# Eight deferred groups of output scatters instead of 17, and destination rows of both attention levels read by slot

## The diff under test

Level 1 no longer gathers destination rows. Level 0 multiplies each of its output rows with 1 at the head of a run and 0 elsewhere, in four pieces (the scale is a column of `head`), before it stores them. Level 1 loads the 512 rows of a group with one plain load of SP (`dl`), PE turns them, and a scan of DVE (`xs`) replaces ACT's copy: with the mask `same` (1 where a slot belongs to the run of the slot before it) it carries the row of the head along the run. Where a run began in the group before, the scan starts from a column of `carry`, which is gathered, turned and copied once at the start of the stage. SP loads the mask (`mk`). The subtraction moves from DVE to POOL, as in level 0. All places of level 1 are new.

`LATE_GROUPS` falls from 17 to 8. The deferred rows are loaded by SP, two groups behind each of the first four loads of rows, and not by ACT in one block at the start; the semaphores count them in twos instead of fours.

```diff
-LATE_GROUPS = 17
+LATE_GROUPS = 8
...
+            dve.memset(kept["carry_rows"][:, :], 0).then_inc(carry_set, 1)
...
+            dve.wait_ge(rows_set, 7)
+            dve.wait_ge(carry_set, 1)
+            dve.tensor_copy(kept["carry_rows"][0:NG, :], head_row[:, 0:1]).then_inc(carry_set, 1)
...
-    {"span": 7, "gs0": 12, "gs1": 32, "gs2": 62, "gs3": 65, "evS": 105, "gd0": 129, "turnS": 139, "gd1": 156,
+    {"span": 7, "gs0": 0, "gs1": 4, "gs2": 24, "gs3": 49, "mk": 56, "mask": 57, "dl": 58, "x": 91, "turnS": 203,
...
+                elif k == place.get("dl"):
+                    sp.wait_ge(*turned[u].before(i))
+                    ph.stand(sp)
+                    sp.dma_start(flat(dst[u][:, :, :]), table_rows(s["table"][level], g)).then_inc(dst_in[u].sem, 16)
+                elif k == place.get("mk"):
+                    sp.wait_ge(*spread_ready[u].before(i))
+                    ph.stand(sp)
+                    sp.dma_start(same[u][:, :], over_partitions(s["same_mask"][bass.ds(g * GROUP, GROUP)])
+                                 ).then_inc(same_in[u].sem, 16)
...
+            if not first:
+                pl.indirect_dma_start(carry_rows[:, :], None, s["table"][level],
+                                      bass.IndirectOffsetOnAxis(ap=kept["carry_rows"][:, 0:1], axis=0)
+                                      ).then_inc(carry_in, 16)
...
-                elif k in dsts:
-                    t = dsts.index(k)
-                    pl.indirect_dma_start(
-                        dst[u][:, t, :], None, s["table"][level],
-                        bass.IndirectOffsetOnAxis(ap=dst_idx[:, ph.down(i, u), t:t + 1], axis=0)
-                    ).then_inc(dst_in[u].sem, 16)
...
+            if not first:
+                pe.wait_ge(carry_in, 16)
+                pe.transpose(bank[-1][1][:, 0, :], carry_rows[:, :], ident[:, :]).then_inc(carry_set, 1)
...
                 elif k == place["q"]:
                     pe.wait_ge(*ends_ready[u].done(i))
+                    if not first:
+                        pe.wait_ge(*spread_ready[u].at(i))
...
-                    act.activation(flat(row[u][:, :, :]), flat(mixed[u][:, :, :]), ACT.Relu
-                                   ).then_inc(row_ready[u].sem, 1)
+                    ph.stand(act)
+                    for t in range(T):
+                        ins = act.activation(row[u][:, t, :], mixed[u][:, t, :], ACT.Relu,
+                                             scale=head[:, bass.ds(ph.down(i, u) * T + t, 1)])
+                    ins.then_inc(row_ready[u].sem, 1)
...
+                if k == place.get("xs"):
+                    dve.wait_ge(*turned[u].at(i, 2))
+                    dve.wait_ge(*same_in[u].at(i))
+                    dve.wait_ge(*skip_mm[u].before(i))
+                    ph.stand(dve)
+                    dve.tensor_tensor_scan(out=flat(dst_f[u][:, :, :]), data0=same[u][:, :], data1=flat(b[:, :, :]),
+                                           initial=carry[:, bass.ds(ph.down(i, u), 1)], op0=ALU.mult, op1=ALU.add
+                                           ).then_inc(spread_ready[u].sem, 1)
...
-                    if not first:
-                        dve.wait_ge(*above_ready[u].at(i))
-                        dve.tensor_tensor(ahead[u][:, :], logit[u][:, 0:GROUP], above[u][:, :], ALU.subtract
-                                          ).then_inc(ahead_ready[u].sem, 1)
...
+                    if isinstance(i, int) and i == 1:
+                        for late in range(u * LATE_GROUPS // CHAINS, (u + 1) * LATE_GROUPS // CHAINS):
+                            sp.dma_start(flat(late_row[late][:, :, :]), group_of(s["out_rows"], late)
+                                         ).then_inc(late_in[late // 2], 16)
...
-            for g in range(LATE_GROUPS):
-                act.dma_start(flat(late_row[g][:, :, :]), group_of(s["out_rows"], g)).then_inc(late_in[g // T], 16)
```

More of the change, by code:

```diff
@@ L1003 @@
      "mean": 758, "mixed": 765, "st_row": 766},
-    {"span": 7, "gs0": 12, "gs1": 32, "gs2": 62, "gs3": 65, "evS": 105, "gd0": 129, "turnS": 139, "gd1": 156,
-     "gd2": 163, "evD": 202, "x": 203, "gd3": 211, "qev": 215, "mask": 225, "lgev": 255, "turnD": 261, "q": 284,
-     "k": 291, "qk": 296, "v": 324, "lg": 325, "parts": 341, "pow": 349, "mx": 377, "msg": 429, "skip": 437,
-     "tot": 438, "totT": 449, "sum": 456, "x1ev": 459, "inv": 463, "sumT": 475, "mean": 478, "mixed": 479,
-     "row": 484, "x1T": 517, "root": 527, "stats": 527, "st_row": 528, "scale": 540, "h_f": 569, "rowT": 586,
-     "st_x1": 646, "st_h": 648},
+    {"span": 7, "gs0": 0, "gs1": 4, "gs2": 24, "gs3": 49, "mk": 56, "mask": 57, "dl": 58, "x": 91, "turnS": 203,
+     "evS": 218, "turnD": 247, "xs": 256, "q": 273, "k": 288, "qev": 290, "qk": 333, "lg": 343, "lgev": 361,
+     "v": 363, "skip": 376, "mx": 420, "diff": 423, "parts": 438, "pow": 439, "msg": 470, "tot": 492, "sum": 504,
+     "totT": 516, "inv": 524, "sumT": 533, "mean": 540, "mixed": 543, "x1T": 562, "stats": 565, "root": 574,
+     "x1ev": 580, "st_x1": 582, "scale": 600, "row": 605, "st_row": 619, "rowT": 622, "h_f": 633, "st_h": 640},
 )
@@ L1022, in attend @@
     minus_half = ph.sb("minus_half", [P, T])
-    src_idx, dst_idx = kept["src_ids" if first else "src_rows"], kept["dst_rows"]
+    src_idx = kept["src_ids" if first else "src_rows"]
+    head = flat(kept["head"][:, :, :])
     src, dst = ph.sbs("src", [P, T, D]), ph.sbs("dst", [P, T, D])
@@ L1037, in attend @@
     if not first:
+        same, carry_rows, carry = ph.sbs("same", [P, GROUP], BF16), ph.sb("carry_rows", [P, D]), ph.sb("carry", [P, P])
         x1_f, h_f = ph.sbs("x1_f", [P, T, P]), ph.sbs("h_f", [P, T, P])
@@ L1042, in attend @@
     src_in = ph.each("src_in", per=T, unit=16)
-    dst_in = ph.each("dst_normed", primed=True) if first else ph.each("dst_in", per=T, unit=16)
+    dst_in = ph.each("dst_normed", primed=True) if first else ph.each("dst_in", unit=16)
     mask_in, x_in = ph.each("mask_in", unit=16), ph.each("x_in", unit=16)
     turned = ph.each("turned", per=2, primed=True)
-    ends_ready = ph.each("ends_ready", per=2)
+    ends_ready = ph.each("ends_ready", per=2 if first else 1)
     qv_mm, kl_mm = ph.each("qv_mm", per=2), ph.each("kl_mm", per=2)
@@ L1059, in attend @@
     if not first:
+        same_in, spread_ready = ph.each("same_in", unit=16), ph.each("spread_ready", primed=True)
+        carry_in, carry_set = ph.sem("carry_in"), ph.sem("carry_set")
         x1_turned, row_turned = ph.each("x1_turned"), ph.each("row_turned", primed=True)
@@ L1110, in _ @@
             pl.wait_ge(half_set, 1)
-            srcs, dsts = [place[f"gs{t}"] for t in range(T)], [place.get(f"gd{t}") for t in range(T)]
+            if not first:
+                pl.indirect_dma_start(carry_rows[:, :], None, s["table"][level],
+                                      bass.IndirectOffsetOnAxis(ap=kept["carry_rows"][:, 0:1], axis=0)
+                                      ).then_inc(carry_in, 16)
+            srcs = [place[f"gs{t}"] for t in range(T)]
             def step(k, i, u):
@@ L1147, in step @@
                     pe.wait_ge(*bank_free[1][u].before(i))
+                    if not first:
+                        pe.wait_ge(carry_set, 2)
                     pe.wait_ge(*dst_in[u].done(i))
@@ L1198, in step @@
                     act.activation(flat(src_f[u][:, :, :]), flat(a[:, :, :]), ACT.Copy).then_inc(ends_ready[u].sem, 1)
-                elif k == place["evD"]:
+                elif k == place.get("evD"):
                     act.wait_ge(*turned[u].at(i, 2))
@@ L1252, in _ @@
             dve.wait_ge(bias_set, 1)
+            if not first:
+                dve.wait_ge(carry_set, 1)
+                dve.tensor_copy(carry[:, :], bank[-1][1][:, 0, :]).then_inc(carry_set, 1)
+                dve.wait_ge(carry_set, 2)
             def by_head(x):
@@ L1964, in relations @@
     zero_set, late_put = ph.sem("zero_set"), ph.sem("late_put")
-    late_in = [ph.sem(f"late_in{q}") for q in range(-(-LATE_GROUPS // T))]
+    late_in = [ph.sem(f"late_in{q}") for q in range(-(-LATE_GROUPS // 2))]
     low_mm, high_mm = ph.each("low_mm", per=T), ph.each("high_mm", per=T)
@@ L2033, in put_late @@
                 g, t = divmod(n * 8 + q // 12, T)
-                if t == 0 and g % T == 0:
-                    pl.wait_ge(late_in[g // T], 16 * min(T, LATE_GROUPS - g))
+                if t == 0 and g % 2 == 0:
+                    pl.wait_ge(late_in[g // 2], 16 * min(2, LATE_GROUPS - g))
                 pl.indirect_dma_start(
@@ L2193, in gnn @@
                      for n in ("dst_rows", "put_rows", "src_rows", "src_ids", "dst_ids", "slot_rows")})
+        kept["carry_rows"] = stack.enter_context(nc.sbuf_tensor("kept_carry_rows", [P, 1], I32))
         run_structure(nc, w, s, kept)
```

6 lines of the change are left out of this document (3 added, 3 removed).

## What the kernel has to compute

```python
edge_index = jnp.stack([src, dst])
h = jnp.maximum(_layernorm(x), 0.0)
x = x + _L0_gnn_ref(h, edge_index, ...)              # two attention levels
h = jnp.maximum(_layernorm(x), 0.0)
x = x + _L1_gnn_ref(h, edge_index, ...)              # mean over in-edges, twice
h = jnp.maximum(_layernorm(x), 0.0)
x = x + _L2_gnn_ref(h, edge_index, ...)              # degree-normalised sums, twice
h = jnp.maximum(_layernorm(x), 0.0)
x = x + _L3_gnn_ref(h, edge_index, edge_type_16, ...)  # one matrix per edge type

def _transformer_conv(x, src, dst, ...):             # one attention level
    q, k, v = x @ qw + qb, x @ kw + kb, x @ vw + vb  # 4 heads of 32
    logits = einsum('ehd,ehd->eh', q[dst], k[src]) / sqrt(32)
    m = segment_max(logits, dst)
    e = exp(logits - m[dst])
    alpha = e / (segment_sum(e, dst)[dst] + 1e-16)
    out = segment_sum(v[src] * alpha, dst)
    return out + x @ sw + sb                         # relu between the two levels
```

## The kernel as it stood

| what | value |
|---|---|
| median of three runs | 4469.79 us |
| the profiled execution | 4458.79 us |
| its span, first to last instruction | 4456.7 us |
| busy: PE, DVE, ACT, POOL | 3621.1, 3095.8, 2381.4, 3109.4 us |
| mean granted clock of PE | 0.905 of full speed |
| attention level 0, from and to about | 1345 to 1776 us |
| attention level 1 | 1781 to 2385 us |
| gcn_out | 3345 to 3808 us |
| relations | 3809 to 4456 us |

### Profiler output for the unedited kernel

How to read it: one execution, slowest core, us unless ns; L and a number is a source line. 1 busy time by engine, 2 the same in 40 slices (tenths; PEclk the granted TensorE clock), 3 DMA queues, 4 the chain that set the end, 5 groups by cost and what they waited for, 6 DMA issues and landing times. The chain is left out here.

```text
span 4456.7 us, 71159 instructions
## 1 busy us (share of the span) xinstructions
PE 3621.1 (81%) x19260; PEld 2529.8 (57%) x19260; DVE 3095.8 (69%) x7957; ACT 2381.4 (53%) x5443; POOL 3109.4 (70%) x2831
## 2 busy tenths in 40 slices
PE   3999999999976887788887999675655657399996
PEld 2777788888853554455554555454334445255553
DVE  4888899999956998577774333454654345299996
ACT  2887788888845776455653222343333334144443
POOL 3777777777747886777775542776767777567776
PEclk9999999999988999899998999777887667699998
DMA  2666665555533332344445663564536444444443
GB/s 64 167 201 179 192 189 193 192 196 201 191 131 98 114 111 88 117 148 142 149 140 193 192 186 123 186 211 152 152 119 192 141 140 149 135 85 84 88 86 39
DMA packets 354535, 652.30 MB, mean 146 GB/s; under 512 B 76958, under 2 KB 134867, under 8 KB 354364
## 3 DMA queue, kind: packets, MB, share of 16 engines
q1 hardware_dynamic: 204316, 429.90, 29.6%
q0 software_dynamic: 98208, 126.26, 14.1%
q10 hardware_dynamic: 51840, 94.39, 5.7%
HBM read 293.55 MB, written 359.48 MB: 147 GB/s over the span
## 5 line engine op out<-in xcount | busy, mean ns | idle before, releaser
L1354 POOL DMA_INDIRECT sage_rows<-table,kept_src_rows x392 | 382.7, 976 | 283.7 <-issue 111.0
L1354 POOL DMA_INDIRECT gcn_rows<-table,kept_src_rows x392 | 391.0, 997 | 138.6 <-issue 119.1
L2025 POOL DMA_INDIRECT out_x<-relational_total,relational_add_row x196 | 326.3, 1665 | 79.6 <-issue 58.8
L703 PE MATMUL dense_bank<-dense_w_lr,dense_g_f 128*128 128x128 f32 (+1 forms) x3136 | 369.0, 276 | 12.4 <-ACT dense_g_f L774 8.1
L703 PEld LDWEIGHTS dense_bank<-dense_w_lr,dense_g_f 128*128 128x128 f32 (+1 forms) x3136 | 359.9, 193 | 14.9 <-ACT dense_g_f L774 9.1
L2103 ACT ACTIVATE relational_weighed<-relational_low,relational_coef 128x128 f32<-128x128 f32 x784 | 218.3, 375 | 196.3 <-PE relational_low L2066 196.3
L319 ACT ACTIVATE dense_h<-dense_xr,dense_norm_shift,dense_norm_scale 128x128 f32<-128x128 f32 (+1 forms) x784 | 311.2, 481 | 1.1 <-DVE dense_norm_shift L296 1.1
L1383 DVE TENSOR_TENSOR_SCAN sage_sums<-run_mask,sage_sums,sage_bank 128x512 f32<-128x512 f32 (+1 forms) x98 | 125.4, 1279 | 225.1 <-PE sage_bank L336 221.5
L900 POOL DMA_INDIRECT row_of_node<-kept_slot_rows,kept_put_rows x196 | 194.8, 994 | 107.0 <-DVE dense_rate_b L833 57.2
L336 PE MATMUL gcn_bank<-gcn_ident,gcn_rows 128*128 128x128 f32 x392 | 81.3, 344 | 229.9 <-DVE gcn_rows L1371 229.9
L273 DVE BATCH_NORM_STATS2 dense_norm_stats<-dense_xr 128x6 f32<-128x128 f32 x1176 | 241.7, 278 | 18.3 <-issue 16.6
(11 more groups left out here) (289 smaller groups left out, 10557.6 us busy)
## 6 DMA issues: line engine op xcount, KB each, us to landing
table<-dense_h SPq DMA_DIRECT2D x144, 512.0 KB
table<-dense_tab SPq DMA_DIRECT2D x144, 512.0 KB
attend_x_row<-slots_x_rows SPq DMA_DIRECT2D x98, 256.0 KB, 3.6
table<-attend_row SPq DMA_DIRECT2D x98, 256.0 KB
sage_x_f<-slots_x_f SPq DMA_DIRECT2D x98, 256.0 KB, 3.4
table<-sage_row ACTq DMA_DIRECT2D x98, 256.0 KB
slots_x_f<-sage_next_x ACTq DMA_DIRECT2D x98, 256.0 KB
gcn_own<-table SPq DMA_DIRECT2D x98, 256.0 KB, 2.9
```

The source lines that it names most:

```text
L703: ins = pe.matmul(bank[u][:wd, j, :], g[:, j, :wd], w_lr[:, c, side * D:(side + 1) * D], start=(c == 0), stop=(c == 1))
L1354: pl.indirect_dma_start(self.rows[u][:, t, :], None, self.table, bass.IndirectOffsetOnAxis(ap=self.idx[:, self.ph.down(i, u), t:t + 1], ax ...
L2025: pl.indirect_dma_start(out, bass.IndirectOffsetOnAxis(ap=add_row[u][:, t:t + 1], axis=0), total[u][:, t, :], None, compute_op=ALU.add).th ...
```

## Measured

Run time went down by 1.4%.

The changed kernel takes 4412.2 us (median of 3 runs, 4399.9 to 4415.8) against 4469.8 before: ratio 0.9861, interval 0.9823 to 0.9899, so 1.4% less and clear of no change. It was forecast at 4397 (4366 to 4432): shorter, as forecast, by 57.6 us instead of 72.8. The profiled execution took 4399.9 us (span 4398.2), 58.9 less than the profiled one before, where the steps summed to 72.1.

A forecast was written before the change was run, and what follows sets the result against it. POOL was taken to bound level 1. From the profiled 4458.8 us, -84.0 - 3 + 1 + 43.9 - 30.0 = -72.1 gave 4386.7; the runs' median lies 11.0 higher, so 4397 us was forecast, range 4366 to 4432.

The forecast's parts named there:

- Level 1, the bound: Level 1: POOL, setting 11.61 us a group, falls to 8.0; DVE's own work becomes 9.47 us a group.
- The wait that takes its place: Level 1: DVE stands 0.39 us before the spread for PE's turn; 9.86 us a group, gain 84.0 us.
- Fill and drain: Start and end of level 1: -3 us, from -8 to +3.
- Level 0: Level 0: the row activation in four scaled pieces, mostly hidden behind a wait for POOL; +1 us (0 to 5).
- gcn_out: gcn_out: nine groups more scatter on POOL, with nothing to cover it; +43.9 us (41 to 46).
- Relational stage: Start of the relational stage: 32 puts instead of 58 ahead of POOL's first sum; gain 30.0 us (24 to 40).
- some 3 us to land: Relational stage: estimated time for SP's late row loads to arrive, giving a first put near 3820.
- (a): Rival, level 1: DVE never waits because PE runs ahead of the plan; 19 us less, 4378 us; chance 0.20.
- (b): Rival, level 1: PE keeps its 0.93 clock; 10.35 us a group, 24 us more, 4421 us; chance 0.20.
- These rows show neither: Argument on (c), level 1: the profile shows neither scan nor subtraction longer where they meet, despite the skill's shared-port lock.
- (c): Rival, level 1: POOL's subtraction stops DVE for its whole 1.36 us; 11.22 us a group, 4462 us; chance 0.05.
- (d): Rival, level 1: PE's clock falls as in gcn_out and PE becomes the bound; some 4580 us, slower; chance 0.05.

The follow-up runs named there:

- the address first: Changed kernel with VectorE's address arithmetic for the carried column in level 1's loop computed before the spread's waits: 4409.0 us, ratio to before 0.9864.
- the turn first: Changed kernel with PE turning level 1's destination rows ahead of the logit product instead of behind it: 4383.8 us, ratio to before 0.9803.
- The subtraction on VectorE: Changed kernel with level 1's subtraction moved back from POOL to VectorE, right behind the running maximum: 4471.2 us, ratio to before 1.0004.
- subtraction on VectorE, turn first: Changed kernel with level 1's subtraction back on VectorE and the destination rows' turn ahead of the logit product: 4421.3 us, ratio to before 0.9898.

## Afterwards

### Why the prediction was right, and where it was short

- **The sum.** Part by part the stages give -73.0 + 1.0 + 0 + 43.4 - 27.3 = -55.9 us against the forecast -72.1, and the changed kernel run again gives -54.3 in the same stages. The other 3 us of the 58.9 come from stages that the change does not touch, above all from the stretch between level 1's drain and gcn_out: 979.2 us instead of 982.1, where it is 979 to 989 in the executions profiled here. That is chance. What was short: level 1 by 11.0 us, fill and drain by 4.0, the relational stage by 2.7.
- **Level 1, the bound.** Right: POOL was the bound, and with four gathers fewer and the subtraction more it is not; it now waits. VectorE is the bound at 9.3 us where it does not wait (forecast 9.47).
- **The wait that takes its place.** The step was right in kind and place, and too small: 9.86 us a group forecast, 10.09 measured, a gain of 73.0 us instead of 84.0. VectorE stands 0.71 us before a spread of the loop, where 0.39 were forecast. The term that was too small is "with an estimated 0.05 for the signal", which no row or run shows: from the end of the turn to the spread it is 0.18 or 0.19 us where no register instruction stands between, and 0.37 to 0.54 in the loop, since VectorE's register instructions run behind the wait. The other terms of that chain came as priced or a little shorter (the logit product starts 0.72 us behind the query-key product, forecast 0.80). The run with the address first gives 8.9 of the 11 us back.
- **Fill and drain.** Forecast -3; from level 0's last maximum to level 1's first it was 1.2 us shorter, and the drain 2.2 longer: +1.0.
- **Level 0.** Nothing, forecast +1: from its first to its last maximum 392.9 us before and 392.8 after.
- **gcn_out.** +43.4 us, forecast +43.9: POOL without a gap.
- **Relational stage.** -27.3 us, forecast -30.0. The scatters took 1.28 us each, but the first started 18.0 us behind gcn_out's last row instead of 11.7, 6.3 later where 4 were assumed. SP ordered the first late rows 11.1 us behind that row, about as assumed; the term that was too small is "some 3 us to land", which no row showed and these two loads did not keep: from that order (3784.51) to the first scatter (3791.38) it was 6.9 us. VectorE's wait was to be 10 to 16 us and is 19.4: besides the later scatters, VectorE itself was ready 41.1 us behind gcn_out's last row instead of 47.2.
- **Rivals.** (a), no wait, is out for the kernel as it stands, and is what the turn first makes of it: 4383.8, forecast 4378. (b) is out: TensorE's clock is 1.00. (c) is out: moving the subtraction back costs 59 us. The query-key product and the mean that run under POOL's subtraction take 0.67 and 0.69 us, as in the kernel without it. The Trainium skill (SBUF — State Buffer, Who interferes with whom) states that a VectorE instruction with at most one input in SBUF, outside its two-port modes, does not contend with GpSimd; these two read one of theirs from PSUM, so here the rule and the trace agree.

But one argument against (c) was misread. "These rows show neither" had no subtraction alone to compare with. The kernel before has one at level 0, and six that start early in a scan with two SBUF inputs:

```profile
1374.81 1.27 POOL L1132 TENSOR_TENSOR attend_ahead<-attend_logit,attend_above 128x512 f32<-128x512 f32 x1
...
1382.79 1.25 DVE L1290 TENSOR_TENSOR_SCAN attend_summed<-attend_keep,attend_summed,attend_message 128x512 f32<-128x512 f32 x1
1382.96 2.15 POOL L1132 TENSOR_TENSOR attend_ahead<-attend_logit,attend_above 128x512 f32<-128x512 f32 x1 [0.51 <-DVE attend_above L1268]
```

The scan keeps its 1.25 us and the subtraction takes 2.15 instead of 1.27; the 42 that meet only the last 0.3 us of a scan take 1.36. So the longer the two lie over each other, the longer the subtraction takes, and the scan does not. In level 1 of the changed kernel no subtraction meets a scan, and all 49 take 1.26 to 1.28 us, so in this kernel's order (c) had nothing to act on. What a scan takes that starts under a running subtraction, no run here shows.

(d) did not come about. The subtraction on VectorE shows what a falling clock would cost: 0.89 us more of standing, a clock of 0.95, and level 1 55.8 us longer, of which the instruction's own 48 x 0.7 us are 34. That the standing is what lets the clock fall is not shown.

### What to carry to other kernels

When a bound engine is relieved, price the next wait down to the queue: what stands between the wait and the waiting instruction in its own engine's order, register arithmetic too, is added to it. And look first at whether the waited-for instruction can go one place earlier in its engine's order: one number in a table gave 28 us of the median here (37 in its stage), and moving one sum among 32 scatters another 17 (20 in its stage). Work that is put off (the late scatters) is free only as far as the engine that takes it has a gap there: each deferred group whose four scatters stand ahead of the awaited sum costs 4 x 1.28 = 5.1 us again once POOL is the last, and saves 4.9.

### What was not expected of the hardware

- Register instructions in the spread's line (45, 36 and 71 to 104 ns) start only when the wait ahead of them in VectorE's queue is over; computed before the wait they cost nothing that the trace shows.
- TensorE's granted clock averaged 0.96 with the engine 90% busy (subtraction on VectorE, turn first), and 1.00 with the same 90% in the changed kernel. The two differ in where it stands still; what decides was not found.
- A subtraction of POOL that starts 0.2 us behind the start of a VectorE scan with two SBUF inputs took 2.15 us instead of 1.27, and the scan no longer than else.
